# Nine of sixteen batches of a shared network moved into the steps of the stage before it

## What was changed

EARLY goes from 4 to 9. Batches 0 to 5 of the shared network are done in steps 5 to 17, a batch in two steps, in pieces that stand between the phases of the graph stage; batches 6, 7 and 8 in steps 17 to 20. Batches 0 to 5 use one PSUM bank (6) for every piece and an fp32 buffer of their own, `h_early`. For that, the transposed rows (`turn_xc`) move from bank 6 to bank 2, which they share with `turn_xn`; `xn_to_sbuf` moves ahead of the adjacency copies. The inputs of the shared network (`xcb`) have four buffers in place of two, each with a semaphore of its own, and four of the seven late batches are loaded before the experts' loop. The experts' tables are made inside step 19. All steps are written out, without a loop. In the last stage three gathers are issued at a time in place of two, behind the load of `xcb`.

```diff
-EARLY = 4
+EARLY = 9
+XCB = 4
...
+        h_early = work[:, 18 * T * D:22 * T * D].rearrange("p (c s) -> p c s", c=FC)
...
-            for half in (0, 1):
+            for half in range(NB // 2 + 2):
                 body(half)
-            with eng.Fori(2, NB // 2 - 1) as half:
-                body(half)
-            for half in range(NB // 2 - 1, NB // 2 + 2):
-                body(half)
+
+        def early_ups(s):
+            if 5 <= s <= 16:
+                return [((s - 5) // 2, c) for c in ((0, 1, 2), (3,))[(s - 5) % 2]]
+            return [(s - 11, c) for c in range(FC)] if 17 <= s <= 19 else []
+
+        def early_gelus(s):
+            return [((s - 5) // 2, c) for c in ((0, 1), (2, 3))[(s - 5) % 2]] if 5 <= s <= 16 else early_ups(s)
+
+        def early_splits(s):
+            if 5 <= s <= 16:
+                return [((s - 5) // 2, h) for h in ((), (0, 1))[(s - 5) % 2]]
+            return [(s - 11, h) for h in range(2)] if 17 <= s <= 19 else []
+
+        def early_downs(s):
+            return [(s - 7) // 2] if 7 <= s <= 17 and s % 2 else [s - 12] if 18 <= s <= 20 else []
...
+        XC_IN = {4: (0,), 6: (1,), 8: (2,), 10: (3,), 12: (4,), 14: (5,), 16: (6,), 17: (7,), 18: (8,)}
...
-            for b in range(4, EARLY + 2):
+            for b in range(EARLY, EARLY + XCB):
                 xc_in(b)
...
             for i in range(NB - EARLY):
-                for b in (2 * i, 2 * i + 1):
-                    if b < NB:
-                        y_in(b)
-                if EARLY + i + 2 < NB:
-                    xc_in(EARLY + i + 2)
+                if EARLY + i + XCB < NB:
+                    xc_in(EARLY + i + XCB)
+                for b in range(3 * i, min(3 * i + 3, NB)):
+                    y_in(b)
...
+            def early_gelu(i, c):
...
+                u, bias = ps[:, early_bank(i, c)], b1[:, E * FC + c:E * FC + c + 1]
+                act.activation(h[:, c], u, ACT.Gelu, bias=bias, scale=1.0 / WS)
+                act.activation(h_hi[:, q, c], u, ACT.Gelu, bias=bias, scale=1.0 / WS).then_inc(sh_h, 1)
...
                     if s0:
                         degrees(half, par)
+                    gelus = early_gelus(b)
+                    if b < 17 and gelus and gelus[0][1] == 2:
+                        early_gelu(*gelus[0])
                     if s3:
                         high(half, par)
                     if s1:
+                        xn_to_sbuf(half, par)
                         adj_to_sbuf(half, par, 0)
                         adj_to_sbuf(half, par, 1)
-                        xn_to_sbuf(half, par)
...
                     if s2:
                         elu(half, par)
+                    if b < 17 and gelus:
+                        early_gelu(*gelus[gelus[0][1] // 2])
                     if s1:
-                        messages(half, par, (0, 1, 2, 3))
+                        messages(half, par, (0, 1))
+                    if b < 17 and gelus and gelus[0][1] == 0:
+                        early_gelu(*gelus[1])
+                    if s1:
+                        messages(half, par, (2, 3))
+                    for i, c in gelus if b >= 17 else ():
+                        early_gelu(i, c)
...
+                    for i in early_downs(b):
+                        early_out(i)
+                    if b == NB + 3:
+                        count_out()
+                        make_tables()
...
+                    for i in early_downs(b):
+                        early_down(i)
                     if s3:
                         turn_xc(half, par)
                     if s1:
                         turn_adj(half, par, 1, 2)
                         turn_adj(half, par, 1, 3)
+                    for i, c in ups if b >= 17 else ups[:1]:
+                        early_up(i, c)
                     if s3:
                         logits(half, par)
                     if s1:
                         project(half, par, (0, 1))
+                    for i, c in ups[1:2] if b < 17 else ():
+                        early_up(i, c)
...
+                    for i, c in ups[2:] if b < 17 else ():
+                        early_up(i, c)
...
+            for b in range(EARLY, NB):
+                shared_down(b, side(b), False)
+                if b + 2 < NB:
+                    shared_up(b + 2, False)
```

More of the change, by code:

```diff
@@ L45, in build @@
     E = Wr.shape[1]
-    assert D == P and S == 512 and F == 512 and E == 8 and NB % 2 == EARLY % 2 == 0
+    assert D == P and S == 512 and F == 512 and E == 8 and NB % 2 == 0
     REG = NB * S + BLK
@@ L165, in build @@
         y_sb = sb("y_sb", [P, SAVES, 2, D])
+        h_early = work[:, 18 * T * D:22 * T * D].rearrange("p (c s) -> p c s", c=FC)
         y_half = sb("y_half", [P, 2, 2, D])
-        xcb = sb("xcb", [P, 2, 2, S], F16)
+        xcb = sb("xcb", [P, XCB, 2, S], F16)
         yg = work[:, 0:RING * 2 * T * D].rearrange("p (r t k d) -> p r t k d", r=RING, k=2, d=D)
@@ L189, in build @@
             sem("up_done"), sem("h_done"), sem("split_hi"), sem("split_done"), sem("down_done"), sem("y_part"), sem("y_done"))
-        xcb_in, out_saved, gathered = sem2("xcb_in"), sem("out_saved"), [sem(f"gathered{r}") for r in range(RING)]
+        xcb_in, out_saved, gathered = [sem(f"xcb_in{r}") for r in range(XCB)], sem("out_saved"), [sem(f"gathered{r}") for r in range(RING)]
         sh_up, sh_h, sh_split, sh_down, sh_comb, sh_add = (
@@ L209, in steps, with early_bank, early_down_bank, early_side @@
         def steps(eng, body):
-            for half in (0, 1):
+            for half in range(NB // 2 + 2):
                 body(half)
-            with eng.Fori(2, NB // 2 - 1) as half:
-                body(half)
-            for half in range(NB // 2 - 1, NB // 2 + 2):
-                body(half)
+        def early_ups(s):
[10 more added lines that the diff above has]
+            return [(s - 7) // 2] if 7 <= s <= 17 and s % 2 else [s - 12] if 18 <= s <= 20 else []
+        def early_bank(i, c):
+            return 6 if i < 6 else (0, 1, 3, 4)[c]
+        def early_down_bank(i):
+            return 5 if i in (6, 8) else 6
+        def early_side(i):
+            return 1 if i < 6 else i % 2
+        def side_users(i):
+            return i if i < 6 else (0, 6, 7)[i - 6]
         def adds(i):
@@ L233, in side @@
         def side(b):
-            return b % 2 if b < EARLY else (b + NK) % 2
+            return (b - EARLY + NK) % 2
+        XC_IN = {4: (0,), 6: (1,), 8: (2,), 10: (3,), 12: (4,), 14: (5,), 16: (6,), 17: (7,), 18: (8,)}
         CUTS = {1: (0,), 2: (1, 2), 3: (3, 4), NB - 1: (5,), NB: (6,), NB + 1: (7, 8)}
@@ L293, in body @@
                             weights_load(n)
-                        if b >= NB:
-                            xc_in(b - NB)
+                        for i in XC_IN.get(b, ()):
+                            xc_in(i)
             def xc_in(b):
                 sp.wait_ge(xc_saved[b % 2], 16 * (b // 2 + 1))
-                if b >= 2:
-                    sp.wait_ge(sh_up, FC * (b - 1))
-                sp.dma_start(xcb[:, b % 2].rearrange("p h s -> p (h s)"), xc_dram[b * P:(b + 1) * P, :]).then_inc(xcb_in[b % 2], 16)
+                if b >= XCB:
+                    sp.wait_ge(sh_up, FC * (b - XCB + 1))
+                sp.dma_start(xcb[:, b % XCB].rearrange("p h s -> p (h s)"), xc_dram[b * P:(b + 1) * P, :]).then_inc(xcb_in[b % XCB], 16)
             def weights_load(n):
@@ L382, in _ @@
             for p in range(2):
-                pool.iota(xr_meta[:, p, :, 0:1], [[2 * P, T], [1, 1]], base=-2 * S * p, channel_multiplier=2, allow_small_or_imprecise_dtypes=True).then_inc(const_made, 1)
+                pool.iota(xr_meta[:, p, :, 0:1], [[2 * P, T], [1, 1]], base=2 * S * p, channel_multiplier=2, allow_small_or_imprecise_dtypes=True).then_inc(const_made, 1)
             pool.dma_start(b1_rows[0:E * FC, :], b1p.rearrange("e (c p) -> (e c) p", p=P)).then_inc(bias_in, 16)
@@ L534, in xc_to_sbuf, with shared_gelu @@
                     act.wait_ge(xc_saved[p], 16 * turn)
-                act.activation(xc[:, p].rearrange("p h s -> p (h s)"), ps[:, 6].bitcast(F16), ACT.Copy).then_inc(xc_out, 1)
-            def shared_gelu(b, q, first):
+                act.activation(xc[:, p].rearrange("p h s -> p (h s)"), ps[:, 2].bitcast(F16), ACT.Copy).then_inc(xc_out, 1)
+            def early_gelu(i, c):
+                q = early_side(i)
+                h = h_early if i < 6 else h_sb[:, q]
+                act.wait_ge(sh_up, FC * i + c + 1)
+                if c == 0 and i >= 1:
+                    act.wait_ge(sh_split, 2 * side_users(i))
+                    act.wait_ge(sh_down, side_users(i))
+                if i == 6 and c == 0:
+                    act.wait_ge(adj_turned, T * NB)
+                u, bias = ps[:, early_bank(i, c)], b1[:, E * FC + c:E * FC + c + 1]
+                act.activation(h[:, c], u, ACT.Gelu, bias=bias, scale=1.0 / WS)
```

(105 more changed lines are left out.)

## The computation

```python
def gnn(x, adj, W_t, b_t, W_h, theta):
    norm = jnp.power(jnp.sum(adj, axis=-1) + 1e-06, -0.5)[..., None]
    f_hom = jnp.einsum('bnd,de->bne', x, theta) * norm
    f_hom = jnp.einsum('bnm,bmd->bnd', adj, f_hom) * norm
    f_het = jnp.einsum('bnd,de->bne', x, W_h)
    gate = jax.nn.sigmoid(jnp.einsum('bnd,de->bne', x, W_t) + b_t)
    return jax.nn.elu(gate * f_hom + (1.0 - gate) * f_het)

def ffn(x, ...):
    shared = gelu(x @ W1s + b1s) @ W2s + b2s
    rw = jax.nn.softmax(x @ Wr, axis=-1)
    topw, topi = jax.lax.top_k(rw, 2)      # weights normalised to sum 1
    ...
    routed = sum over the two chosen experts of weight * (gelu(x @ W1p + b1p) @ W2p + b2p)
    return shared + routed

x = x + gnn(_layernorm(x), adj, ...)       # x: (16, 512, 128), adj: (16, 512, 512)
x = x + ffn(_layernorm(x), ...)
```

## Baseline

| what | value |
|---|---|
| median of three runs | 611.53 us |
| the profiled execution's own time | 610.0 us |
| its span in the trace | 608.2 us |
| busy in the whole span: TensorE / VectorE / ScalarE / GpSimd | 507.2 / 497.3 / 396.2 / 346.2 us |
| busy between 120 and 240 us: TensorE / VectorE / ScalarE / GpSimd | 100.4 / 100.5 / 81.9 / 95.4 us |
| busy between 240 and 300 us (drain): TensorE / VectorE / ScalarE | 39.5 / 41.3 / 32.5 us |
| busy between 530 and 608 us (last stage): TensorE / VectorE / ScalarE | 61.1 / 63.6 / 47.5 us |

### One profiled run, no edit

The page is one execution under the profiler, slowest core; times in us unless marked ns, Lnnn a source line. Parts: engine busy times, 40 slices in busy tenths (PEclk is TensorE's granted clock), DMA queues, the critical chain, the costliest instruction groups (busy, mean ns, idle before and its releaser), DMA issues.

```text
span 608.2 us, 17931 instructions
## 1 busy us (share of the span) xinstructions
PE 507.2 (83%) x4818; PEld 395.5 (65%) x4819; DVE 497.3 (82%) x1507; ACT 396.2 (65%) x938; POOL 346.2 (57%) x370
## 2 busy tenths in 40 slices
PE   1878888888888977667799999999999999398784
PEld 1555665565566655435578888888888887266554
DVE  2488888888888988867289999999999998568897
ACT  2776776766666766375567676766667675477671
POOL 5122878887888787766046666666666677300000
PEclk9999899999998999777999999999999999989997
DMA  8474665555555643523222223233232221359822
GB/s 265 154 221 150 180 191 182 174 177 175 185 201 173 215 158 132 167 84 111 75 69 88 85 89 87 81 91 92 80 87 87 83 82 38 124 189 293 255 73 70
DMA packets 86225, 83.82 MB, mean 138 GB/s; under 512 B 8412, under 2 KB 66418, under 8 KB 86194
## 3 DMA queue, kind: packets, MB, share of 16 engines
q1 hardware_dynamic: 77266, 65.78, 35.3%
q0 software_dynamic: 8928, 17.67, 8.6%
HBM read 52.73 MB, written 27.41 MB: 132 GB/s over the span
## 4 chain that ended last, share of the span: by engine, by line
PE 43%; DVE 17%; issue 12%; POOL 10%; ACT 9%; DMA 5%; SPq 1%; ACTq 1%; DVEq 1%; POOLq 0%
PE ps L1268 8%; PE ps L1252 6%; POOL expert_rows L440 5%; PE ps L1105 5%; PE ps L1254 5%; PE ps L1253 5%; PE ps L1271 4%; DVE x_all L983 3%; DMA xcb<-xn_t 2%; PE ps L1241 2%; ACT h_hi L544 2%; PE ps L1073 2%; POOL rs L423 2%; DVE work L647 2%; ACT adj_sb L543 2%
## 5 line engine op out<-in xcount | busy, mean ns | idle before, releaser
L461 POOL DMA_INDIRECT expert_out<-y_sb,dest x142 | 149.0, 1050 | 89.1 <-issue 61.0
L440 POOL DMA_INDIRECT expert_rows<-xr,idx x128 | 136.0, 1063 | 49.4 <-issue 35.6
L608 ACT ACTIVATE adj_sb<-ps,b 128x256 f32<-128x256 f32 x284 | 111.2, 474 | 65.0 <-PE ps L1254 59.4
L1268 PE MATMUL ps<-w,h_hi 128*128 x568 | 97.4, 273 | 1.3 <-issue 0.6
L1005 DVE TENSOR_TENSOR h_lo<-adj_sb,h_hi 128x1024 f16<-128x1024 f32 x71 | 87.6, 1234 | 2.4
L1252 PE MATMUL ps<-xb,w 128*128 128x256 f16 x284 | 77.7, 274 | 3.7 <-ACT xb L617 0.9
L1271 PE MATMUL ps<-w,h_lo 128*128 x568 | 78.2, 219 | 0.0
L1253 PE MATMUL ps<-xb,w 128*128 128x256 f16 x284 | 77.5, 273 | 0.0
L1254 PE MATMUL ps<-xb,w 128*128 128x256 f16 x284 | 77.4, 273 | 0.0
L543 ACT ACTIVATE adj_sb<-ps,b 128x512 f32<-128x512 f32 x64 | 45.3, 708 | 34.3 <-PE ps L1200 30.3
L1132 PE MATMUL ps<-work 128*128 128x128 f32 x512 | 63.0, 283 | 1.7 <-issue 1.4
(11 more groups left out here) (165 smaller groups left out, 1185.3 us busy)
## 6 DMA issues: line engine op xcount, KB each, us to landing
adj_sb<-in_adj_dram SPq DMA_DIRECT2D x16, 1024.0 KB, 5.6
rows_sb<-expert_rows SPq DMA_DIRECT2D x71, 130.0 KB
work<-in_x_dram SPq DMA_DIRECT2D x32, 256.0 KB
work<-expert_out SPq DMA_DIRECT2D x16, 512.0 KB, 4.7
x_all<-work SPq DMA_DIRECT2D x16, 256.0 KB
xn_t<-xc SPq DMA_DIRECT2D x16, 256.0 KB
xcb<-xn_t SPq DMA_DIRECT2D x16, 256.0 KB, 3.3
out_dram<-x_all SPq DMA_DIRECT2D x16, 256.0 KB, 2.2
```

The lines of the kernel that those rows point to most:

```text
L440: pool.indirect_dma_start(rows, bass.IndirectOffsetOnAxis(ap=idx[:, p, j:j + 1], axis=0), xr[:, p, j % T].bitcast(I32), None).then_inc(sca ...
L461: pool.indirect_dma_start(ytok, bass.IndirectOffsetOnAxis(ap=dest[:, 2 * k + h:2 * k + h + 1], axis=0), y_sb[:, k % SAVES, h], None, bound ...
L608: last = act.activation(h_sb[:, q, c, 0:BLK], ps[:, 2 * q + c // 2, (c % 2) * BLK:(c % 2 + 1) * BLK], ACT.Gelu, bias=b1[:, bass.ds(e * FC ...
L1268: pe.matmul(ps[:, 4 + q, 2 * s * D:2 * (s + 1) * D], h_hi[:, q, c, s * P:(s + 1) * P], w, start=(c == 0 and s == 0), stop=False)
```

## A guess before measuring

It took no engine as full in the filled steps, ScalarE's work plus some waits setting their new length, and VectorE as bounding the last stage. 611.5 - 22 (last stage) - 10 (drain) + 35 (twelve steps) gave about 615 us, range 597 to 632.

## Measured

The edit cost 8.9% of the run time.

The changed kernel took 666.37 us against 611.57 us, both medians: 1.0892 of the time before, 95% interval 1.0852 to 1.0932, slower by 54.8 us. One of its four runs, of 681.2 us, was in a slower state of the chip and is left out of the ratio. The profiled execution's span is 665.1 us. From its page: busy time of each engine, then ScalarE's busy tenths and TensorE's granted clock in 40 slices of the span.

The account below looks back on a forecast made before the run.

Parts of the forecast that it names:

- slower: Whole kernel: the change makes it slower than the kernel before; chance 0.53.
- the case that Tanh can stay with Gelu: ScalarE in the twelve steps: six table loads of 1.28 us in two steps; otherwise eight.
- 16 to 17.3 us of a step: ScalarE in each of the twelve steps: its work with the added activations and table loads.
- its order with TensorE and VectorE leaves it some waits: I take 17.4: Twelve steps: each takes 17.4 us, 2.9 us more than before, 35 us in all.
- The drain: End of the graph stage: one batch and its serial chain less, tables moved up, about 10 us saved.
- The last stage: Shared batches after the experts: seven for 12, 14.9 us less VectorE, fewer waits for xcb, 22 us saved.
- the sum: Whole kernel: 611.5 - 22 - 10 + 35, about 615 us.
- The faster case that was named: Twelve steps: new Gelus lie wholly in ScalarE's waits, 18 us added against 32 saved, 598 us; faster had chance 0.40.

## Review

### Why the prediction was wrong

The way was right (slower, for the table loads), though barely called: slower had a chance of 0.53, and the 615 us that was forecast (range 597 to 632) lay 3.5 us above the kernel before. The size was not: 666.37 us was measured, in place of 611.57.

**The main cause.** In these traces ScalarE loads a table (1283 ns) whenever Gelu follows Exp or Exp comes behind Gelu, and the change makes that happen six times in two steps. With Tanh in place of Gelu in the moved pieces, which takes the 36 loads away and leaves the activations, the changed kernel took 631.72 us in place of 666.37; with the 36 loads put alone into the kernel before, by Gelus of one element, that one took 647.70 us in place of 611.91. So the loads alone cost about 35 us, the largest part of the 54.8 us.

**The count and the busy time were right.** Six loads of 1.28 us in two steps were forecast for the case that Tanh can stay with Gelu, and six there are. ScalarE was to need 16 to 17.3 us of a step; it is busy 194.5 us in twelve steps, 16.2 us each. The Trainium skill, "ScalarE activation tables: per-element evaluation and per-set limits" (What a function is on this engine), says that two functions in different sets are one table load of 1283 ns apart and two of one set none. The trace agrees: 1283 ns at every load.

**The step that failed: "its order with TensorE and VectorE leaves it some waits: I take 17.4".** This is the length of a step in us, 14.5 before, and made 35 us for the twelve steps that take the moved batches in. Beside the 16.2 us that ScalarE came to, it leaves 1.2 us of idle time in a step. ScalarE kept 4.3 us (51.4 us in twelve steps, 53.1 before), a step came to 20.5 us, and the twelve steps grew by 73.7 us. ScalarE's idle time was not room: it waits for TensorE and VectorE, which wait for ScalarE in their turn, and work put into that ring lengthens the ring. The loads put alone into the kernel before show it without the rest of the change: 48.5 us of work more on ScalarE, 39.9 us of time more in the twelve steps. TensorE also slowed there (busy 160.2 us in place of 141.0 for nearly the same matmuls, at a granted clock of 0.89 of full speed in place of 1.00); how much of the 39.9 us came that way is open. The prediction added up busy times of one engine where it should have added the new pieces to the chain of waits of the step, and it gave the moved matmuls and splits no time at all.

**What else is in the 73.7 us.** Taking the loads away gives 39.1 of them, and leaving out two matmuls of three in the moved pieces then another 12.7 (206.8 to 194.1 us). The last 21.9 us belong to what is left: the activations themselves, VectorE's splits, the remaining matmuls and the move of the transposed rows to a bank that they share. That move, put alone into the kernel before, cost 2.6 us in these steps and 4.1 us ahead of them (618.48 us in all, in place of 611.70). How the rest divides wasn't separated; without the loads ScalarE still has 26.5 us more to do than before.

**The drain: 10 us less forecast, 0.8 us more measured.** The drain is the last steps of the graph stage, from step 17 to the first block of the experts. The batches behind it are gone, and TensorE now meets the first blocks' rows 3.0 us after their loads are sent in place of 11.4. But three shared batches stand within its steps, and the zero rows that close each expert's region, and are sent ahead of those loads, come 42.4 us after step 17 in place of 30.9. So the trace shows the gain given back ahead of the loads; no run tested which of the moved parts did it.

**The last stage: 22 us less forecast, 23.9 measured.** VectorE splits and adds seven shared batches in place of twelve, and the waits for their inputs are gone: in that stage the up projection's first matmuls waited 0.3 us in all, where they had waited 9.9 us for DMA. How much of it is due to the fewer batches and how much to the new order of the loads wasn't separated. Two smaller losses had no term in the sum: 3.6 us ahead of the twelve steps, much as with the rows' move alone, and 2.7 us in the experts' blocks, whose cause wasn't looked into.

**The faster case that was named**, that the Gelus lie wholly in ScalarE's waits, is the opposite of what the runs show: of 48.5 us put into them, the waits took up 8.6.

### What to carry to other kernels

Idle time of an engine is room only if what it waits for doesn't wait for it. Where the engines of a step release one another in a ring, price a new piece by its length on the chain of waits, not by the idle share of its engine: with 29% of its time idle (49.1 of 167.7 us), ScalarE took up less than a fifth of the added loads and their one-element Gelus (8.6 of 48.5 us).

Count the changes of activation table in ScalarE's order before mixing two stages: here 18 activations of one element, whose table the activations around them do not use, brought 36 loads. The saving in the last stage (23.9 us) was less than the cost of the loads alone (about 35 us).

### What the runs showed of the hardware that was not expected

With the table loads in the steps TensorE's granted clock is lower, and the same matmuls take longer. In the twelve steps the clock was 0.98 of full speed before and 0.86 after, 1.00 in the kernel before with its steps written out and 0.89 with the loads put into it alone. There TensorE was busy 141.0 us without the loads and 160.2 us with them; in the changed kernel it was 193.8 us, and 174.6 us with Tanh in place of Gelu, which takes the loads away. Both differences are 19.2 us.

One place in the changed kernel shows the order of events: two loads on ScalarE, the Tanh behind them, and the matmuls of the projection, which wait for VectorE's work on that Tanh's result (start, length, engine, line; in brackets the idle time before). Below are the windows before and behind the fall of the granted clock, which is the third number from the end.

```profile
144.27 1.28 ACT L560 ACT_TABLE_LOAD   x1
...
146.21 1.28 ACT L579 ACT_TABLE_LOAD   x1
...
148.91 0.29 ACT L534 ACTIVATE work<-ps 128x128 f32<-128x128 f32 x1
...
149.66 0.89 PE L1163 MATMUL ps<-w_gnn,work 128*128 128x384 f32 x2 [2.34 <-DVE work L734]
```

```profile
147.30:150.50 3.20, 0.86 (x4) 0.32 (x4) 1.22 (x5) 2.31 (x7) 1.57 (x2) 1.00 0.74 279
151.00:155.20 4.20, 2.85 (x19) 1.19 (x19) 4.20 (x21) 2.40 (x7) 0.56 (x2) 0.50 0.40 127
```

Then the 32 matmuls of one batch's products with its adjacency (homophily), at this low clock and, one step later, when the clock had fallen and was back at full speed from 175 us on:

```profile
155.21 6.63 PE L1190 MATMUL ps<-work 128*128 128x128 f32 x32
...
177.86 3.73 PE L1190 MATMUL ps<-work 128*128 128x128 f32 x32
```

```profile
155.20:161.80 6.60, 6.60 (x40) 6.60 (x38) 4.97 (x26) 3.14 (x10) 3.79 (x4) 0.55 0.33 100
177.90:181.60 3.70, 3.70 (x35) 3.70 (x34) 3.31 (x18) 3.68 (x10) 1.19 (x2) 1.00 0.26 75
```

TensorE stood idle for 2.34 us behind the loads, and from 151 us its granted clock was 0.50, the level of 1.2 GHz. The group ran almost wholly at it and took 6.63 us; at 2.4 GHz it took 3.73 us. So part of what the loads cost is paid on TensorE. Not every slow group comes from a load, though: over the twelve steps these groups were busy 46.5 us before, 56.5 us after, 57.4 us with the loads alone, but still 54.5 us in the changed kernel with Tanh, without a load. That the idle time brought the clock down is read from the order of events here; no run tests it by itself.

In ScalarE's own order a load costs its own length and no more: behind the load at 189.62 us the Gelu starts at 190.92 us, 1.30 us later, and the activation ahead of it had ended 0.02 us before. It is so at all 36 loads of the changed kernel's twelve steps, but for three whose activation then waits for VectorE. The Trainium skill, "ScalarE: Activation LUTs" (What ACT_TABLE_LOAD costs), adds a drain to it and gives about 2.66 us for a switch. The trace shows no such drain, and the measurement decides. By that price 36 loads would be 96 us, an estimate from the page, where 39.1 and 39.9 us were measured in the twelve steps.
